# Attention: 51 value products of a row placed behind five score chunks in place of four

**Profiler page.** One profiled execution on the slowest core, in us unless ns is written; L12 is line 12 of the kernel. 1 busy time (PEld: TensorE's weight loads), 2 busy tenths in 40 slices (PEclk: granted clock), 3 DMA queues, 4 the chain that ended last, 5 costly groups with the idle time before them and its releaser, 6 DMA issues. The chain is left out here.

```text
span 2674.4 us, 53048 instructions
## 1 busy us (share of the span) xinstructions
PE 2214.1 (83%) x20036; PEld 1184.3 (44%) x20036; DVE 2475.5 (93%) x3614; ACT 2010.5 (75%) x1862; POOL 1427.8 (53%) x1863
## 2 busy tenths in 40 slices
PE   8899999788887887778887788877877888878886
PEld 4454455334444444444444444444444444444443
DVE  6998757699999999999999999999999999958997
ACT  4455444378888888888888888888888888865654
POOL 2432223145667676676766667676676766540001
PEclk9999999967778888887878877788778777779999
DMA  7566554599999999999999999999999999990000
GB/s 229 144 158 139 109 119 106 131 193 178 198 184 200 208 175 208 198 191 190 204 203 176 207 202 188 190 198 202 182 202 196 187 201 174 188 216 30 16 21 24
DMA packets 1406581, 445.80 MB, mean 167 GB/s; under 512 B 1337444, under 2 KB 1377892, under 8 KB 1405224
## 3 DMA queue, kind: packets, MB, share of 16 engines
q1 hardware_dynamic: 1391288, 402.62, 80.6%
q10 hardware_dynamic: 15120, 41.05, 5.7%
HBM read 80.70 MB, written 44.12 MB: 47 GB/s over the span
## 5 line engine op out<-in xcount | busy, mean ns | idle before, releaser
L914 DVE TENSOR_SCALAR_CACHE_REDUCE arena<-a_ps_s 128x1281 f32<-128x1281 f32 (+1 forms) x1280 | 1823.7, 1487 | 14.3 <-PE a_ps_s L854 7.7
L961 ACT ACTIVATE arena<-arena,a_bias,a_row_scale 128x3328 uint8<-128x3328 f32 (+1 forms) x512 | 1560.5, 3049 | 231.3 <-POOL a_bias L1026 231.1
L854 PE MATMUL a_ps_s<-arena,q_rep 96*128 96x512 bf16 (+2 forms) x3840 | 1201.8, 434 | 346.2 <-DVE arena L914 317.0
L854 PEld LDWEIGHTS a_ps_s<-arena,q_rep 96*128 (+1 forms) x3840 | 310.3, 108 | 780.1 <-DVE arena L914 451.4
L867 PEld LDWEIGHTS a_ps_o<-v_head,a_nT 128*128 128x128 f16 x13056 | 525.9, 102 | 255.1 <-issue 140.8
L867 PE MATMUL a_ps_o<-v_head,a_nT 128*128 128x32 f16 x13056 | 514.6, 182 | 19.5 <-POOL a_nT L1034 18.2
L1033 POOL CAST a_nT<-arena 128x1664 int16<-128x1664 uint8 x256 | 402.2, 1571 | 201.9 <-DMA arena<-arena 200.3
L1034 POOL CAST a_nT<-arena 128x1664 int16<-128x1664 uint8 x256 | 403.6, 1577 | 0.0
L1022 POOL TENSOR_SCALAR a_row_max<-a_row_max,a_part_max 128x1 f32<-128x1 f32 x256 | 92.5, 361 | 347.3 <-DVE arena L914 340.6
L376 POOL TENSOR_TENSOR p_rest<-p_kq,p_parts 128x512 f32<-128x512 f32 (+1 forms) x51 | 75.2, 1475 | 287.7 <-ACT p_parts L486 287.7
L406 PE MATMUL p_ps_k<-p_wkv,p_ctxT 128*128 128x512 f32 (+1 forms) x408 | 186.1, 599 | 0.0
(11 more groups left out here) (151 smaller groups left out, 1923.0 us busy)
## 6 DMA issues: line engine op xcount, KB each, us to landing
k_parts_transposed<-arena SPq DMA_DIRECT2D x25, 768.0 KB, 6.6
values<-arena SPq DMA_DIRECT2D x51, 256.0 KB, 6.6
p_ctx<-in_ctx_dram SPq DMA_DIRECT2D x25, 512.0 KB, 5.0
arena<-k_parts_transposed ACTq DMA_DIRECT2D x42, 240.1 KB, 4.3
arena<-in_L_ffn_W_dram SPq DMA_DIRECT2D x8, 1024.0 KB, 8.0
arena<-k_parts_transposed ACTq DMA_DIRECT2D x42, 160.1 KB, 3.6
a_late_v<-values ACTq DMA_DIRECT2D x21, 288.0 KB, 4.3
a_late_v<-values ACTq DMA_DIRECT2D x21, 256.0 KB, 4.3
```

The source lines that it names most:

```text
L854: last = nc.tensor.matmul(ps_s[:, b, n0:n0 + w], q, k_parts[0:3 * HD, slot, start[c] + n0:start[c] + n0 + w], start=True, stop=True)
L914: nc.vector.tensor_scalar(s_row[:, u, start[c]:start[c] + size[c]], ps_s[:, (u + c) % 2, 0:size[c]], 1.0, None, ALU.mult, ALU.max, accum_o ...
L961: nc.scalar.activation(out, s_row[:, u, keys_of_half[half]], ACT.Exp, scale=row_scale[:, u, 0:1], bias=bias[:, u:u + 1], accum_out=zsum[:, ...
```

**Old kernel.**

| | before |
|---|---|
| median of 3 runs | 2678.7 us (2675.73 to 2684.06) |
| span of the profiled execution | 2674.4 us |
| TensorE matmul busy | 2214.1 us (83%) |
| VectorE busy | 2475.5 us (93%) |
| ScalarE busy | 2010.5 us (75%) |
| GpSimd busy | 1427.8 us (53%) |

**Computes.**

```python
q = _fq_sym(q, axis=-1); k = _fq_sym(k, axis=-1); v = _fq_sym(v, axis=2)
attn = jnp.einsum('bhqd,bhkd->bhqk', q, k)
attn = jax.nn.softmax(attn.astype(jnp.float32), axis=-1)
attn = _fq_unsigned(attn, axis=-1)      # 8 bits, scaled by the row's maximum
out = jnp.einsum('bhqk,bhkd->bhqd', attn, v)
```

**Patch.** The value products of a row are split into five parts (10, 10, 10, 10, 11), one behind each chunk of scores, in place of four (13, 13, 13, 12) behind chunks 1 to 4. The wait for the second transpose moves into the loop, since tile 26 is now inside a part.

```diff
-    V_PARTS = {1: (0, 13), 2: (13, 26), 3: (26, 39), 4: (39, KT)}
+    V_PARTS = {0: (0, 10), 1: (10, 20), 2: (20, 30), 3: (30, 40), 4: (40, KT)}
...
                 if lo == 0:
                     pe.wait_ge(unpacked, row + 1)
                     after_first(pe, o_taken, row - 1)
-                if lo == HALF_TILES:
-                    pe.wait_ge(turned[u][1], (row - u) * 8 + 16)
                 for j in range(lo, hi):
+                    if j == HALF_TILES:
+                        pe.wait_ge(turned[u][1], (row - u) * 8 + 16)
                     last = nc.tensor.matmul(ps_o[:, u, 0:HD], nT[:, u, j, :], v_head[:, v_slot, j, :],
                                             start=(j == 0), stop=(j == KT - 1))
```

**Estimate beforehand.** VectorE was taken to set the pace, with 14.3 us idle before its score chunks as the most to win. 2678.7 - 5 (more room) + 10 (earlier wait) = 2683.7, about 2683 us, range 2667 to 2706 us.

**After the run.** The kernel now needs 1.2% more time.

The changed kernel takes 2710.7 us (median of 4 runs, 2708.51 to 2714.87) beside 2681.22 us before in the same comparison: a ratio of 1.0118, 95% interval 1.0098 to 1.0138. The medians differ by 29.5 us. The profiled execution has a span of 2710.9 us.

A forecast was written before the change was run, and what follows sets the result against it.

The forecast's parts named there:

- the sum: Whole kernel: 2678.7 us before, minus 5 us gain, plus 10 us cost, giving 2683.7, about 2683 us.
- likeliest case: Whole kernel: time within 0.3% of before, chance 0.40; faster was given 0.23 and slower 0.37.
- the reason that it gave: Behind chunk 0, a row's first products need GpSimd's unpacked bytes about 1.4 us earlier and wait; together 10 us.
- the even load: On TensorE: evenly spread products keep its clock at full more often; with transposes in time, 12 us of idle return.
- the strongest way to the other side: TensorE's clock full more often and transposes in time: 12 of 14.3 us idle taken back, 2667 us; faster: chance 0.23.
- Ten products behind a chunk of scores leave more room than thirteen: In TensorE's slow stretches, fewer products make it less late for VectorE's next chunk; gain estimated at 5 of 14.3 us.
- At most some 14 us can be won.: VectorE paces the stage with 1280 score chunks of 1487 ns; its 14.3 us idle before them bounds the gain.
- The products' earlier wait for GpSimd's unpacked bytes costs 10 us.: First products behind chunk 0: thirty rows lose 0.15 us and a handful one microsecond, together 10 us.

**Why the prediction was wrong.**

The kernel became slower by a ratio of 1.0118, at 2710.7 us, where 2683 us and at most 2706 us were forecast; no term of the sum led to that upper end. The forecast lay on the slower side by 4 us, and its likeliest case was no change beyond 0.3%. That it leaned to the right side is luck, since the reason that it gave is not the one that was found.

**The main cause** is TensorE's clock. With products behind all five chunks the mean granted clock in the attention fell from about 0.79 to 0.605. A row (one head, 128 queries) costs 7.38 us at the lower clock and 7.06 us at the full one, in both kernels, since a chunk of scores takes TensorE 1.25 us in place of 0.72 us and some chunks then come 0.1 us or more late for VectorE; the rows wholly at the lower clock went from 3 to 161 of 251. In the traces the attention grew by 34.7 us, and 33.5 us of that are in ordinary rows, not in stalled ones (over 7.6 us). The proof is a run that kept the even order and added 320 columns that nobody reads to each of the five parts: the clock rose to 0.99 between 1000 and 1500 us, and the time fell from 2710.7 to 2670.3 us. With the even order but the products no earlier than before, the kernel was as slow as the changed one, 2716.0 us, at a clock of 0.60.

**The step that failed** is the one on the clock. The sum had no term for it, which puts at nothing what measured some 30 us: it held the clock fixed, while the page showed it between 7 and 8 tenths in this stage, so that it had room to move either way. The prediction had the even load as a reason for a higher clock, and only as the strongest way to the other side, at 2667 us. There its sign was reversed: the even order stays at the lower level for 27.6 us at a time where the old one stayed 5.6 us. The Trainium skill, page "TensorE: Matmul & The Clock Gate", section "What's actually happening", says that the throttled state is the default and that activity releases it. The run with idle columns agrees: with 1600 more columns in each row the clock was 0.99 in place of 0.58. But the busy share in the profile does not tell which level is granted: after the change TensorE's matmuls were busy for 34.53 of 35 us in a stretch whose clock stayed at 0.50.

**"Ten products behind a chunk of scores leave more room than thirteen", worth 5 us.** Nothing of it was seen. At the lower clock a row takes 7.37 us in the even order and 7.38 us in the old one, and a chunk of scores starts 0.06 to 0.08 us after its buffer is free, behind ten products as behind thirteen. The loss there is in the scores' own 1.25 us, which are too long between the freeing of a buffer and VectorE's next chunk.

**"At most some 14 us can be won."** The page's 14.3 us of idle time before VectorE's chunks were read as all that VectorE loses. Late starts of about 0.1 us are largely missing there: over the rows, the kernel before spent 32.1 us above 7.06 us a row, 25.5 us of them in ordinary rows. In the even order with idle columns 4.6 us were left in ordinary rows.

**"The products' earlier wait for GpSimd's unpacked bytes costs 10 us."** The mechanism is there, and the size was too large. With one product alone behind chunk 0, so that the wait was early and the spread nearly as before, the kernel took 5.9 us more (a ratio of 1.0019, interval 1.0005 to 1.0034). In the changed kernel itself the cost was not seen: the products wait less for GpSimd than before, 16.0 us beside 18.2. Why is not shown. GpSimd waited less for its transposes there, 106.7 us beside 200.3, but slower rows need not bring that: the equally slow run without the early wait, in which a row's products also end a chunk later, had 204.1 us.

What stays open is what in the even order keeps the clock down. It is not simply the lack of a place without products: with three parts of 17 behind chunks 1 to 3, and so two such places side by side, the clock was 0.73, lower than the 0.81 before, and the kernel 0.54% slower.

**What to carry to other kernels.**

Before reordering matmuls of an engine that is "off the critical path", look at its granted clock by stretch: where it stands between its two levels, the order of the work can move it, and then every row pays. Price such a stage as two row times, one at each level, and treat the share between them as an unknown of the prediction, in both directions. A cheap test is filler: columns that nobody reads, added to matmuls that are there anyway; if the granted clock rises and the kernel gets faster with more work, the clock was a cause.

**What was not expected of the hardware.**

TensorE can look busy and stay at its lower clock. In the changed kernel, 1521 to 1556 us:

```profile
1521.00:1556.00 35.00, 34.53 (x307) 18.50 (x308) 34.49 (x49) 30.66 (x25) 24.70 (x33) 0.50 1.10 203
```

In the same stretch of time, the run with 320 idle columns added to each part has matmuls busy for 27.07 of 35 us at a clock of 1.00. Its timeline has gaps of 0.2 to 0.4 us before each chunk of scores, and the chunks take 0.72 us:

```profile
1526.34 0.72 PE L854 MATMUL a_ps_s<-arena,q_rep 96*128 96x512 bf16 x3 [0.32 <-DVE arena L916]
1526.90 0.55 PE L868 MATMUL a_ps_o<-v_head,a_nT 128*128 128x352 f16 x11
1527.85 0.71 PE L854 MATMUL a_ps_s<-arena,q_rep 96*128 96x512 bf16 x3 [0.40 <-DVE arena L916]
```

So a busy share near 99% went with the lower clock and a lower busy share with the full one: the share says how long instructions lasted, and at the lower clock they last longer.
